# A graph network's second layer: the adjacency matrix cast to float16 in DRAM during the first layer, and loaded transposed

## The chip, the cores and the metric

The kernel runs on one core of a Trainium2 chip. The metric is the device time of one execution in microseconds (us). Three executions of a kernel are timed, and one more is profiled; durations come from the profiled one.

## The reference

There are N = 4096 nodes with 256 features, and a 4096 x 4096 adjacency matrix of float32 zeros and ones (no ones beyond those drawn; the diagonal is added in the first layer). Cut to what matters:

```
def layer0(x, adj):                                   # 8 heads of 64
    a = maximum(adj, eye)
    q, k, v = (einsum('nd,hdk->hnk', x, W) for W in (Wqs, Wks, Wvs))
    s = einsum('hqk,hmk->hqm', q, k) / 8 + 0.01 * eye - 1e16 * (1 - a)
    return einsum('hqm,hmk,hko->qo', softmax(s), v, Wo)

def layer1(h, adj):
    deg = sum(adj, axis=1, keepdims=True) + 1e-5
    neigh = (adj / deg) @ h
    return relu(neigh @ W_neigh.T + b_neigh + h @ W_self.T + b_self)

x = layernorm(x + layer0(x, adj))
return layernorm(x + layer1(x, adj))
```

## The kernel before, in words

All instructions are placed by hand: each engine has its own program, and semaphores tie them together. The kernel has four stages.

The first makes K, V and Q planes from x. Keys and values stay in SBUF as pairs of float16 numbers, a high and a low part (`kstack`, `vstack`).

The second stage is the heads. T = 32 tiles of 128 query rows, H = 8 heads each, make 256 slots; `slot(t, h)` is written once for each engine. For a head the 4096 columns are four chunks of 1024. TensorE computes scores (L534), VectorE adds the mask and takes the maximum (L955), ScalarE takes the exponential (L758). The probabilities must be transposed before they meet the values. Chunks 0 and 1 are transposed by TensorE (L554). Chunks 2 and 3 (`CROSS`) are split into a high and a low float16 plane, by ScalarE (L765) and GpSimd (L448, L454), and SyncE starts four DMA transposes a head, 128 x 1024 elements each, into `crossT` (L314, L318). TensorE uses them at L574 and the others at L565. GpSimd also makes the next tile's mask `addmask` from pieces of the adjacency rows that SyncE loads to `flank` (L264, L442), in the slots of head 5 and 6. SyncE's queue also holds loads of q (L281) and of x, and the store of the first layer's rows (L322).

The third stage, the linear part, is the first layer norm's end and the products with both 256 x 256 matrices, in float32 (L660, L669). Its result g = h W_neigh^T is kept as a high and a low float16 part, `gsplit`. Because the product with W_neigh is taken first, the aggregation that follows is adj @ g.

The fourth stage is the aggregation, tile after tile of 128 rows:

- SyncE loads the tile's rows of `adj` in float32, 2 MB, into one of two buffers (`adj32`, which lie over `addmask` and `flank`; L390, L394, L405);
- ScalarE converts them to float16 (`adj16`) and sums the row for the degree (L834 for the first two tiles, in eight pieces within the linear stage; L860 after);
- TensorE transposes 32 blocks of 128 x 128 against `ident16` into PSUM (L690), and ScalarE and VectorE copy them back to SBUF as `adjT` (L867, L1106);
- TensorE multiplies each block by 512 columns, the high and low part of g side by side, into one bank of PSUM (L701);
- ScalarE scales the low half (L873), VectorE adds the high half (L1112) and does the bias, relu, residual and second layer norm (L1120 to L1136) with ScalarE's square root (L878); SyncE stores the tile (L410).

The transposes of tile t + 1 are written between the quarters of tile t:

```
for k in range(4):
    if not (last and i == 1):
        turn_adj(t + 1, 1 - i, k)
    if k == 0 and not first:
        pe.wait_ge(neigh_ready, t - 1)
    aggregate(t, i, k)
```

Of the kernel before, what the change touches and what calls it, by code (L numbers as in the profile page):

```python
# [21 lines left out]
def gnn_two_layers(nc, x, adj, Wks, Wqs, Wvs, Wo, W_neigh, b_neigh, W_self, b_self, out):  # L22
# [36 lines left out]

    with ExitStack() as ctx:  # L60
# [33 lines left out]
        adj32 = [addmask[:, :], flank[:, :]]  # L94
# [29 lines left out]
        gsplit = vflat[:, 0:2 * T * D].rearrange("p (t s d) -> p t s d", t=T, s=2)  # L124
        adj16 = [vflat[:, 2 * T * D + i * N:2 * T * D + (i + 1) * N] for i in range(2)]
        adjT = [vflat[:, 2 * T * D + (2 + i) * N:2 * T * D + (3 + i) * N] for i in range(2)]
# [28 lines left out]
        deg_raw = [carve(5990 + i, 1) for i in range(2)]  # L155
        deg_part = [carve(5992 + NC * i, NC) for i in range(2)]
        ident16 = carve(6016, P // 2).bitcast(F16)
# [22 lines left out]
        def head(t, h, k):  # L180
# [29 lines left out]
        adj1_loaded = [sem(f"adj1_loaded_{i}") for i in range(2)]  # L210
# [4 lines left out]
        eps_ready, bias_ready, ident16_ready = sem("eps_ready"), sem("bias_ready"), sem("ident16_ready")  # L215
# [5 lines left out]
        adj16_ready, adjT_made, adjT_by_act, adjT_by_dve = (  # L221
            sem("adj16_ready"), sem("adjT_made"), sem("adjT_by_act"), sem("adjT_by_dve"))
        agg_done, agg_lo_ready, deg_part_ready, deg_raw_ready, inv_deg_ready, neigh_ready, z_step = (
            sem("agg_done"), sem("agg_lo_ready"), sem("deg_part_ready"), sem("deg_raw_ready"),
            sem("inv_deg_ready"), sem("neigh_ready"), sem("z_step"))
# [5 lines left out]
        out_rows = out.rearrange("(t p) d -> t p d", p=P)  # L231

# [15 lines left out]
        def _(sp):  # L248
# [139 lines left out]

            sp.wait_ge(masked_ready, T * H * NC)
            sp.dma_start(adj32[0], adj_rows[0]).then_inc(adj1_loaded[0], 16)  # L390
# [3 lines left out]
            sp.dma_start(adj32[1], adj_rows[1]).then_inc(adj1_loaded[1], 16)  # L394
            store_tile(T - 1)
            sp.wait_ge(y_stored, 16 * T)
            sp.dma_start(h32[:, T - 1, :], scratch_rows[T - 1]).then_inc(y_last_loaded, 16)
            def next_adj(t2):
                for i in range(2):

                    if isinstance(t2, int) and t2 == 0:
                        sp.wait_ge(deg_part_ready, NC * (i + 1))
                    else:
                        sp.wait_ge(adj16_ready, 2 * t2 + i - 1)
                    sp.dma_start(adj32[i], adj_rows[2 * t2 + i + 2]).then_inc(adj1_loaded[i], 16)  # L405

            def store_out(t2):
                for i in range(2):
                    sp.wait_ge(out_ready, 2 * t2 + i + 1)
                    sp.dma_start(out_rows[2 * t2 + i], o_tile[i]).then_inc(out_stored[i], 16)  # L410

            next_adj(0)
            with sp.Fori(1, T // 2 - 1) as t2:
                next_adj(t2)
                store_out(t2 - 1)
            store_out(T // 2 - 2)
            store_out(T // 2 - 1)
# [5 lines left out]
        def _(pool):  # L423
# [61 lines left out]
        def _(pe):  # L485
# [188 lines left out]
            def turn_adj(t, i, k):  # L674

                if k == 0:
                    if isinstance(t, int) and t < 2:
                        pe.wait_ge(deg_part_ready, NC * (t + 1))
                    else:
                        pe.wait_ge(adj16_ready, t - 1)  # L680
# [513 lines left out]
```

## Time and profile before

| | us |
|---|---|
| median of three executions (2913.53 to 2917.3) | 2915.1 |
| profiled execution, its own time | 2916.43 |
| its span, first to last instruction | 2914.6 |
| TensorE busy in the span | 2853.4 (98%) |
| VectorE, ScalarE, GpSimd busy | 2302.2, 2285.7, 1490.6 |
| granted TensorE clock, mean | 0.997 of full |
| bytes moved by DMA | 460.88 MB |

The span is what the trace covers; the profiled execution took 1.8 us more than it. Line numbers such as L701 are those of the kernel before. PE is TensorE's matmul, PEld its weight load, DVE VectorE, ACT ScalarE, POOL GpSimd, SP SyncE; a q behind a name is that engine's instruction queue.

### The profile page before, as it was taken

To read this page: it belongs to the slowest core of one execution; us is meant where nothing else is said; L and a number is where in the kernel's file an instruction comes from. 1 tells how busy PE (TensorE), PEld (TensorE's weight loads), DVE (VectorE), ACT (ScalarE), POOL (GpSimd) and SP (SyncE) were. 2 spreads that over 40 slices of the span, in tenths; PEclk is the share of its full clock that TensorE was granted. 3 is DMA by queue.
4 is the path that set the end of the run, shared out by engine and by line. 5 is a ranking of instruction groups with operands and counts; after the bars stand their busy time and mean duration, and the time that the engine had idled before them with its cause. 6 is when DMAs were issued, how large, how long until landed. Compare 5 with 4: busy or idle time off the path is not lost.

```text
span 2914.6 us, 81852 instructions
## 1 busy us (share of the span) xinstructions
PE 2853.4 (98%) x27656; PEld 2097.4 (72%) x27656; DVE 2302.2 (79%) x4839; ACT 2285.7 (78%) x3970; POOL 1490.6 (51%) x904
## 2 busy tenths in 40 slices
PE   8999999999999999999999999999999999999999
PEld 4447777777777777777777777777777777745555
DVE  2368888888888888888888888888888888845555
ACT  3258888888888888888888888888888888845654
POOL 0016666666666666666666666666666666500000
PEclk9999999999999999999999999999999999999999
DMA  6628877777777777777777777777777777655674
GB/s 196 152 54 156 151 156 155 156 155 155 153 151 151 151 153 152 151 153 153 155 155 155 156 156 156 157 152 151 150 147 150 151 153 154 123 185 190 262 262 153
DMA packets 1206276, 460.88 MB, mean 158 GB/s; under 512 B 1161936, under 2 KB 1183696, under 8 KB 1200080
## 3 DMA queue, kind: packets, MB, share of 16 engines
q1 hardware_dynamic: 1206224, 460.23, 72.0%
q8 instruction: 27, 0.44, 0.1%
q14 instruction: 25, 0.20, 0.0%
HBM read 166.46 MB, written 16.78 MB: 63 GB/s over the span
## 4 chain that ended last, share of the span: by engine, by line
PE 86%; SPq 4%; DMA 3%; DVE 2%; issue 2%; POOL 2%; ACT 1%; DVEq 0%; POOLq 0%; ACTq 0%
PE banks L534 26%; PE banks L565 14%; PE banks L574 13%; PE banks L554 13%; PE banks L701 8%; PE banks L509 4%; PE banks L591 2%; PE banks L690 2%; PE banks L669 2%; SPq L318 2%; DMA flank<-in_adj_dram 2%; PE banks L518 1%; SPq L314 1%; DVE addmask L940 1%; POOL prob L454 1%
## 5 line engine op out<-in xcount | busy, mean ns | idle before, releaser
L955 DVE CUSTOM_DVE_ANT_0 prob<-banks,addmask 128x1024 f32<-128x1024 f32 x1024 | 1245.5, 1219 | 256.7 <-PE banks L534 166.6
L758 ACT ACTIVATE prob<-prob,neg_max 128x1024 f32<-128x1024 f32 x1024 | 1168.4, 1153 | 25.1 <-DVE neg_max L962 24.6
L454 POOL TENSOR_TENSOR prob<-prob,flank 128x1024 f16<-128x1024 f32 x512 | 1095.6, 2140 | 128.5 <-ACT flank L765 88.3
L448 POOL CAST flank<-prob 128x1024 f16<-128x1024 f32 x256 | 265.3, 1036 | 868.5 <-ACT prob L758 865.3
L967 DVE TENSOR_TENSOR probT<-banks,probT 128x512 f16<-128x512 f32 x1024 | 676.0, 681 | 31.5 <-ACT probT L770 31.5
L534 PE MATMUL banks<-kstack,q_hi 128*128 128x512 f16 x2048 | 609.4, 379 | 30.2 <-DVE chunk_max L955 28.3
L534 PE MATMUL banks<-kstack,q_lo 128*128 128x512 f16 x2048 | 609.1, 379 | 0.0
L565 PEld LDWEIGHTS banks<-vstack,probT 128*128 128x128 f16 x8192 | 510.7, 98 | 127.4 <-issue 10.3
L565 PE MATMUL banks<-vstack,probT 128*128 128x128 f16 x8192 | 583.8, 219 | 3.2 <-DVE probT L967 2.7
L770 ACT ACTIVATE probT<-banks 128x512 f16<-128x512 f32 x1024 | 555.1, 597 | 33.5 <-PE banks L554 1.0
L574 PE MATMUL banks<-vstack,crossT 128*128 128x128 f16 x8192 | 541.8, 219 | 4.0 <-DMA crossT<-prob 4.0
L574 PEld LDWEIGHTS banks<-vstack,crossT 128*128 128x128 f16 x8192 | 500.9, 98 | 57.8 <-DMA crossT<-prob 5.1
L554 PE MATMUL banks<-ident,prob 128*128 128x128 f32 x4096 | 534.4, 273 | 1.5 <-ACT prob L758 1.5
L554 PEld LDWEIGHTS banks<-ident,prob 128*128 128x128 f32 x4096 | 438.9, 140 | 1.9 <-ACT prob L758 1.7
L534 PEld LDWEIGHTS banks<-kstack,q_lo 128*128 128x128 f16 x2048 | 200.4, 98 | 241.7
L776 ACT ACTIVATE row_low<-banks,inv_sum 128x64 f32<-128x64 f32 x256 | 80.3, 314 | 259.1 <-PE banks L565 259.1
L765 ACT ACTIVATE flank<-prob 128x1024 f16<-128x1024 f32 x256 | 271.5, 1061 | 2.2 <-DMA crossT<-prob 2.2
L534 PEld LDWEIGHTS banks<-kstack,q_hi 128*128 128x128 f16 x2048 | 177.0, 98 | 101.3 <-DVE chunk_max L955 39.9
L701 PE MATMUL banks<-vstack 128*128 128x512 f16 x1024 | 241.2, 379 | 0.0
L758 ACT ACTIVATION_READ_ACCUMULATOR prob<-prob,neg_max 128x1 f32 x1024 | 208.7, 204 | 0.0
L442 POOL TENSOR_SCALAR addmask<-flank 128x1024 f32<-128x1024 f32 x128 | 132.8, 1046 | 58.5 <-DMA flank<-in_adj_dram 55.8
L701 PEld LDWEIGHTS banks<-vstack 128*128 128x128 f16 x1024 | 95.0, 98 | 91.6
(80 smaller groups left out, 1594.8 us busy)
## 6 DMA issues: line engine op xcount, KB each, us to landing
flank<-in_adj_dram SPq DMA_DIRECT2D x128, 512.0 KB, 4.3
addmask<-in_adj_dram SPq DMA_DIRECT2D x16, 2048.0 KB, 7.6
flank<-in_adj_dram SPq DMA_DIRECT2D x16, 2048.0 KB, 9.6
q_planes<-vstack SPq DMA_DIRECT2D x8, 1024.0 KB, 5.9
q_hi<-q_planes SPq DMA_DIRECT2D x128, 64.0 KB, 2.4
q_lo<-q_planes SPq DMA_DIRECT2D x128, 64.0 KB, 2.3
kstack<-vstack SPq DMA_DIRECT2D x16, 512.0 KB, 8.1
crossT<-flank SPq DMA_TRANSPOSE x512, 3.3
```

The lines of the kernel that those rows point to most:

```text
L448: pool.tensor_copy(high_plane[:, 1, :], prob[:, h % 2, 3 * CHUNK:N]).then_inc(plane_high_ready[1], 1)
L454: pool.tensor_tensor(low_plane(h, i), prob[:, h % 2, first:first + CHUNK], high_plane[:, i, :], ALU.subtract).then_inc(plane_low_ready[i], 1)
L534: mm = pe.matmul(score_ps[c % 2][:, b, :], q[:, h, :], kstack[:, h, c * CHUNK + b * SUB:c * CHUNK + (b + 1) * SUB], start=(part == 0), sto ...
L554: mm = pe.transpose(bank_of(s)[:, b * P:(b + 1) * P], prob[:, h % 2, m * P:(m + 1) * P], ident[:, :])
L565: mm = pe.matmul(av_ps, probT[:, s % NPT, b, part, :], vstack[:, h, s * BS + b, :], start=(s == 0 and b == 0 and part == 0), stop=(s == 2 ...
L574: mm = pe.matmul(av_ps, crossT[:, i, part, b, :], vstack[:, h, CROSS[i] * CB + b, :], start=False, stop=False)
L701: mm = pe.matmul(banks[:, 4 + i, :], adjT[i][:, m * P:(m + 1) * P], gsplit[:, m].rearrange("p s d -> p (s d)"), start=(m == 0), stop=(m == ...
L758: act.activation(cols, cols, ACT.Exp, bias=neg_max[:, h % 2:h % 2 + 1], accum_out=chunk_sum[:, h % 2, c:c + 1]).then_inc(exp_ready, 1)
L765: act.activation(high_plane[:, 0, :], prob[:, h % 2, 2 * CHUNK:3 * CHUNK], ACT.Copy).then_inc(plane_high_ready[0], 1)
L770: act.activation(probT[:, s % NPT, :, 0, :], bank_of(s).rearrange("p (b q) -> p b q", b=BS), ACT.Copy).then_inc(hi_ready, 1)
L955: dve.tensor_tensor_reduce(prob[:, h % 2, cols], score_ps[c % 2].rearrange("p b n -> p (b n)"), addmask[:, cols], 1.0, LOWEST, ALU.add, AL ...
L967: dve.tensor_tensor(probT[:, s % NPT, :, 1, :], bank_of(s).rearrange("p (b q) -> p b q", b=BS), probT[:, s % NPT, :, 0, :], ALU.subtract). ...
```

## The change

During the heads GpSimd starts, at the beginning of each slot, one DMA that reads 16 rows of `adj` in DRAM and writes them as float16 to a new DRAM tensor `adj16`: an eighth of a tile per head, 256 in all. Before it starts one, it waits for the one before. In the second layer SyncE loads each tile of `adj16` with one DMA transpose of 128 x 4096 elements straight into `adjT`, which now has four buffers, in the places of `addmask` and `flank`. The first four are started when the last cast has landed and the heads no longer use these places. The float32 loads, the conversion, the transposes by TensorE and the copies back are gone. The degree is no longer summed by ScalarE: two columns of ones stand behind the high part of g, so that a column of the product is the row's sum, and the product is two matmuls a block, of 258 and 256 columns, into two banks.

```diff
+    adj16 = nc.dram_tensor("adj16", [N, N], F16, kind="Internal").ap()
-        adj32 = [addmask[:, :], flank[:, :]]
+        NT = 4
+        adjT = [(addmask, flank)[i // 2][:, (i % 2) * N // 2:(i % 2 + 1) * N // 2].bitcast(F16).rearrange(
+            "p (m q) -> p m q", q=P) for i in range(NT)]
...
+        DW = D + 2
+        gsplit = vflat[:, 0:T * (D + DW)].rearrange("p (t n) -> p t n", t=T)
+        g_hi, g_ones, g_lo = gsplit[:, :, 0:D], gsplit[:, :, D:DW], gsplit[:, :, DW:DW + D]
...
+            sp.wait_ge(adj_cast, 16 * T * H)
             sp.wait_ge(masked_ready, T * H * NC)
-            sp.dma_start(adj32[0], adj_rows[0]).then_inc(adj1_loaded[0], 16)
             sp.wait_ge(mask_ready, T * NC)
             for i in range(2):
                 sp.wait_ge(crossed[i], 32 * T * H)
-            sp.dma_start(adj32[1], adj_rows[1]).then_inc(adj1_loaded[1], 16)
+            for i in range(NT):
+                sp.dma_start_transpose(adjT[i], adj16_rows[i]).then_inc(adjT_loaded[i], 16)
+
+            def next_adj(quad, i):
+                sp.wait_ge(agg_done, NT * quad + i + 1)
+                sp.dma_start_transpose(adjT[i], adj16_rows[NT * quad + i + NT]).then_inc(adjT_loaded[i], 16)
+
+            def store_out(quad, i):
+                sp.wait_ge(out_ready, NT * quad + i + 1)
+                sp.dma_start(out_rows[NT * quad + i], o_tile[i % 2]).then_inc(out_stored[i % 2], 16)
+            ...
+            with sp.Fori(1, T // NT - 1) as quad:
+                for i in range(NT):
+                    next_adj(quad, i)
+                    if i < 2:
+                        store_out(quad - 1, i + 2)
                     else:
+                        store_out(quad, i - 2)
...
+            PH = P // H
+            def cast_adj(t, h):
+                rows = slice(h * PH, (h + 1) * PH)
+                pool.dma_start(adj16_rows[t][rows, :], adj_rows[t][rows, :], max_dma_last_dim=8192
+                               ).then_inc(adj_cast, 16)
+            cast_adj(0, 0)
+            def cast_next(t, h):
+                wait_apart(pool, adj_cast, 16 * (t * H + h + 1))
+                if h + 1 < H:
+                    cast_adj(t, h + 1)
+                elif not isinstance(t, int) or t + 1 < T:
+                    cast_adj(t + 1, 0)
+
             def slot(t, h):
                 g1, h1, _ = head(t, h, 1)
                 more = later(t, 0) and (not isinstance(t, int) or t + 1 < T)
+                if later(t, 0):
+                    cast_next(t, h)
                 if live(g1):
                     plane_high(g1, h1)
                     plane_low(g1, h1, 1)
...
+            def aggregate(t, i):
+                hi, lo = banks[:, 4 + 2 * (i % 2), 0:DW], banks[:, 5 + 2 * (i % 2), 0:D]
+                for m in range(T):
+                    pe.matmul(hi, adjT[i][:, m, :], gsplit[:, m, 0:DW], start=(m == 0), stop=(m == T - 1))
+                    mm = pe.matmul(lo, adjT[i][:, m, :], g_lo[:, m, :], start=(m == 0), stop=(m == T - 1))
+                mm.then_inc(agg_done, 1)
             pe.wait_ge(g_lo_ready, T)
+            pe.wait_ge(ones_ready, 1)
+            def quad_of(quad, first=False):
+                for i in range(NT):
+                    t = NT * quad + i
+                    pe.wait_ge(adjT_loaded[i], 16 * (quad + 1))
+                    if not (first and i < 2):
+                        pe.wait_ge(neigh_ready, t - 1)
+                    aggregate(t, i)
...
             def degree(t, i):
+                dve.wait_ge(agg_done, t + 1)
+                dve.tensor_scalar(deg[i], banks[:, 4 + 2 * i, D:D + 1], DEG_EPS, None, ALU.add).then_inc(deg_ready, 1)
+                dve.wait_ge(deg_ready, t + 1)
                 dve.reciprocal(inv_deg[i], deg[i]).then_inc(inv_deg_ready, 1)
...
+            def tile(t, i, stored):
+                degree(t, i)
+                neighbours(t, i)
+                add_and_relu(t, i)
+                normalise(t, i, stored)
```

## Rows read from the trace of the kernel before

**Rows 1.** The page: its busy line, chain by engine and by line

```profile
PE 2853.4 (98%) x27656; PEld 2097.4 (72%) x27656; DVE 2302.2 (79%) x4839; ACT 2285.7 (78%) x3970; POOL 1490.6 (51%) x904
PE 86%; SPq 4%; DMA 3%; DVE 2%; issue 2%; POOL 2%; ACT 1%; DVEq 0%; POOLq 0%; ACTq 0%
```

**Rows 2.** Stages: us, busy us (instructions) by engine, clock, DMA share, GB/s

```profile
206.00:2546.00 2340.00, 2308.47 (x24813) 1809.64 (x24812) 2033.67 (x4224) 2012.43 (x3596) 1478.83 (x889) 1.00 0.76 152
2567.30:2630.60 63.30, 63.30 (x192) 30.25 (x193) 32.59 (x91) 28.88 (x79) 0.00 (x0) 0.98 0.34 134
2630.60:2908.90 278.30, 278.18 (x2048) 157.07 (x2045) 149.47 (x381) 161.82 (x156) 0.00 (x0) 1.00 0.61 226
```

**Rows 3.** The chain in order of time (start, us): aggregation, then heads

```profile
2635.00 1.73 PE banks L701 x8
2637.17 1.73 PE banks L701 x8
2900.15 8.65 PE banks L701 x40
...
1500.20 0.89 PE banks L574 x16
```

**Rows 4.** In order of time: the linear stage's end and the kernel's tail

```profile
2630.41 2.42 PE L690 MATMUL banks<-prob,vstack 128*128 128x128 f16 x40
2631.36 0.41 DVE L1071 TENSOR_TENSOR vstack<-banks,vstack 128x256 f16<-128x256 f32 x1
2908.82 0.47 ACT L873 ACTIVATE prob<-banks,prob 128x256 f32<-128x256 f32 x1 [3.92 <-PE banks L701]
2912.04 0.41 DVE L1136 TENSOR_SCALAR prob<-prob 128x256 f32<-128x256 f32 x1
```

**Rows 5.** Groups by line: the degree's two instructions (count, busy us, mean ns)

```profile
L1098 DVE TENSOR_SCALAR prob<-prob 128x1 f32<-128x1 f32 x32 | 4.9, 154 | 3.2
L1100 DVE RECIPROCAL prob<-prob 128x1 f32<-128x1 f32 x32 | 5.3, 164 | 1.1
```

**Rows 6.** SyncE's instructions, ns min/median/max: a DMA transpose, an output store

```profile
L314 SPq DMA_TRANSPOSE crossT<-flank x512: 1231/1239/2348, 199.8 to 2546.1; - x171
L410 SPq DMA_DIRECT2D out_dram<-prob x32: 332/355/367, 2649.5 to 2912.5; - x32
```

**Rows 7.** DMA issues: count, KB each, median us from issue to landing

```profile
flank<-in_adj_dram SPq DMA_DIRECT2D x128, 512.0 KB, 4.3
crossT<-prob SPq DMA_TRANSPOSE x512, 3.2
out_dram<-prob SPq DMA_DIRECT2D x32, 128.0 KB, 1.7
kstack<-x_plus_attention SPq DMA_DIRECT2D x3, 1024.0 KB, 10.1
```

**Rows 8.** DMA from 1497.5 to 1499 us, while transposes run: busy tenths, GB/s

```profile
DMA  9999999999999999975346799999999999999999
GB/s 225 164 198 198 259 205 171 218 239 225 164 184 205 177 177 191 178 151 110 69 96 130 164 198 212 218 225 225 239 232 198 212 225 191 205 184 232 225 205 191
```

**Rows 9.** DMA from 1500.7 to 1502.3 us, 256-byte reads of DRAM alone

```profile
DMA  3544513677765431001336667875653000000024
GB/s 128 173 115 96 122 38 90 160 179 160 160 154 116 96 71 26 13 0 38 90 83 141 147 147 186 198 160 128 135 109 64 13 0 0 0 0 0 13 58 96
```

**Rows 10.** Four slots of the heads, columns as in rows 2

```profile
1040.04:1048.83 8.79, 8.79 (x99) 6.87 (x97) 8.30 (x18) 7.83 (x15) 5.32 (x4) 1.00 0.64 123
1002.74:1011.52 8.78, 8.78 (x98) 6.87 (x97) 7.64 (x17) 7.82 (x15) 5.32 (x3) 1.00 0.75 148
1020.75:1031.26 10.51, 10.51 (x106) 8.39 (x105) 8.44 (x19) 7.82 (x15) 5.31 (x4) 1.00 0.90 185
1066.39:1076.95 10.56, 8.96 (x99) 6.87 (x97) 9.64 (x18) 7.84 (x15) 6.32 (x4) 1.00 0.81 166
```

**Rows 11.** GpSimd in order of time, [idle before <-releaser]

```profile
1048.83 1.04 POOL L448 CAST flank<-prob 128x1024 f16<-128x1024 f32 x1 [3.07 <-ACT prob L758]
...
1066.39 1.04 POOL L448 CAST flank<-prob 128x1024 f16<-128x1024 f32 x1 [0.33 <-ACT prob L758]
1067.58 2.14 POOL L454 TENSOR_TENSOR prob<-prob,flank 128x1024 f16<-128x1024 f32 x1
1070.33 1.04 POOL L442 TENSOR_SCALAR addmask<-flank 128x1024 f32<-128x1024 f32 x1 [0.61 <-DMA flank<-in_adj_dram]
```

**Rows 12.** In order of time: a transpose's issue, its use, and VectorE's L940

```profile
1054.97 1.29 SPq L318 DMA_TRANSPOSE crossT<-prob  x1
1060.15 1.06 PE L574 MATMUL banks<-vstack,crossT 128*128 128x128 f16 x16
1067.77 2.10 DVE L940 TENSOR_TENSOR addmask<-addmask,diag_floor 128x128 f32 x1
```

More of the change, by code:

```diff
@@ L671, in _ @@
                     mm.then_inc(linear_made, 1)
[L674 to L680, printed above, removed]
-                if not (isinstance(t, int) and t == 0):
-                    if k == 0:
-                        pe.wait_ge(adjT_by_act, t)
-                    else:
-                        pe.wait_ge(adjT_by_dve, 3 * t + k - 3)
-                bank = banks[:, k, :].bitcast(F16)
-                for b in range(8):
-                    m = 8 * k + b
-                    mm = pe.transpose(bank[:, b * P:(b + 1) * P], adj16[i][:, m * P:(m + 1) * P],
-                                      ident16[:, :])
-                mm.then_inc(adjT_made, 1)
@@ L694, in aggregate @@
-            def aggregate(t, i, k):
-                if k == 0:
-                    pe.wait_ge(adjT_by_act, t + 1)
-                else:
-                    pe.wait_ge(adjT_by_dve, 3 * t + k)
-                for b in range(8):
-                    m = 8 * k + b
-                    mm = pe.matmul(banks[:, 4 + i, :], adjT[i][:, m * P:(m + 1) * P],
-                                   gsplit[:, m].rearrange("p s d -> p (s d)"),
-                                   start=(m == 0), stop=(m == T - 1))
-                if k == 3:
-                    mm.then_inc(agg_done, 1)
@@ L707, in _ @@
-            pe.wait_ge(hT_ready, T)
-            pe.wait_ge(ident16_ready, 1)
-            for k in range(4):
-                turn_adj(0, 0, k)
-            pe.wait_ge(g_lo_ready, T)
-            def pair(t2, first=False, last=False):
-                for i in range(2):
-                    t = 2 * t2 + i
-                    for k in range(4):
-                        if not (last and i == 1):
-                            turn_adj(t + 1, 1 - i, k)
-                        if k == 0 and not first:
-                            pe.wait_ge(neigh_ready, t - 1)
-                        aggregate(t, i, k)
@@ L723, in _ @@
-            pair(0, first=True)
-            with pe.Fori(1, T // 2 - 1) as t2:
-                pair(t2)
-            pair(T // 2 - 1, last=True)
+            def aggregate(t, i):
[4 more added lines that the diff above has]
+                mm.then_inc(agg_done, 1)
@@ new lines, in _ @@
+            pe.wait_ge(g_lo_ready, T)
+            pe.wait_ge(ones_ready, 1)
+            def quad_of(quad, first=False):
+                for i in range(NT):
+                    t = NT * quad + i
[3 more added lines that the diff above has]
+                    aggregate(t, i)
+            quad_of(0, first=True)
+            with pe.Fori(1, T // NT) as quad:
+                quad_of(quad)
@@ L878, in deviation @@
                 act.activation(std1[i], mean_var1[i][:, 1:2], ACT.Sqrt, bias=eps_col).then_inc(std1_ready, 1)
[L880 to L882 removed]
+            with act.Fori(0, T // 2) as t2:
                 for i in range(2):
[L884 to L901 removed]
+                    scale_low(2 * t2 + i, i)
+                    deviation(2 * t2 + i, i)
         @block.vector
```

146 lines of the change are left out of this document (29 added, 117 removed).

## The prediction

> **What bounds the kernel now.** I read the page's busy line and chain first. TensorE is busy for 98% of the span and carries 86% of the chain [rows 1]; the reader should see one bound engine, and what matters is what each stage gives TensorE to do. So next come the stages [rows 2]. In the heads TensorE is busy for 2308.5 of 2340 us, in the linear stage and the aggregation for all of it: 63.3 and 278.3 us. ScalarE and VectorE are at 162 and 149 us of the aggregation's 278, DMA at 0.61. So removing their work there gives nothing; removing TensorE's does.
>
> The chain in order of time shows what that work is [rows 3]: eight matmuls of 512 columns take 1.73 us (216.3 ns each), and the next eight start 2.17 us after. Between them lie eight transposes: 0.44 us. A tile is four of these, 8.69 us; 32 make 278. Float16 matmuls of 128 columns, each with a weight load of its own, run at 0.89 us for 16, 55.6 ns each, so 55 ns are enough for a pair of load and matmul.
>
> **TensorE's part.** A transpose of 128 columns goes and one matmul of 512 columns becomes two, of 258 and 256, with two weight loads. From 55.6 ns at 128 columns and 216.3 at 512 [rows 3] a column costs 0.418 ns and a matmul 2.0 ns besides: 109.9 ns and 109.1 ns. A tile is 32 x 219.0 = 7.01 us, and 32 tiles 224.2 us. The two loads hide: 55.6 ns is enough for a load and its matmul, and there are 109 for each.
>
> Before, the transposes of tile 0 (32 x 55.6 ns) covered the wait for the last of g: they start at 2630.41, and VectorE's last L1071 ends at 2631.77 [rows 4]. Now TensorE stands for these 1.4 us and some 0.05 for the semaphore. So the last matmul ends at 2630.4 + 1.4 + 224.2 = 2856.0, against 2908.8: 52.8 us less. The tail from there is 5.8 us [rows 2, 4]; in it the degree, 0.15 + 0.16 us [rows 5] and semaphores, now lies on the path, as it is read from the product: +0.5. The linear stage is all TensorE [rows 2], so that ScalarE's conversions in it go without gain. Sum for the second layer: -52.3 us.
>
> **The loads keep up, I judge.** A tile is now one DMA transpose of 1 MB, against 7.01 us of TensorE. The trace has none that reads DRAM, and none so large. A transpose of 256 KB out of SBUF holds SyncE for 1.24 us [rows 6], four of them 4.96, and with the store's 0.36 [rows 6] 5.3 us a tile. While such transposes run, the DMA engines show busy for nearly all of the time at some 205 GB/s [rows 8], which is 5.1 us for 1 MB; the 128 KB store adds some 0.6 at that rate. That is 5.7 us, below 7.01. As for DRAM as the source: reads of 256-byte pieces of DRAM (q) show around 160 GB/s at a busy share of 0.7 [rows 9], some 229 GB/s when busy, no slower than pieces out of SBUF. The lower bound is the rate of the aggregation's plain traffic, 226 GB/s at share 0.61 [rows 2], or 2.8 us. The upper bound is the slowest large load of rows of 1 KB, 10.1 us [rows 7], though four of these were in flight together. I take 5.1, the nearest kind. Four tiles are loaded under the linear stage's 63 us; so the time of 28 loads at T each matters only if 14 + 28 T exceeds 224, that is T over 7.5 us.
>
> The Trainium skill speaks against the source: "DMA: Bandwidth & Descriptors", section "Why small descriptors are slow (HBM only)", says that descriptors of 256 bytes pay some 27% overhead on HBM that SBUF-to-SBUF traffic does not. Laid on top of 5.1 us that estimate is 6.5 us, plus the store about 7.1, at the edge of TensorE's 7.0 and still under 7.5; the rate in [rows 9] shows no such loss.
>
> **The rest of a tile** is a chain after its last matmul: from L873's start to L1136's end 3.6 us [rows 4], plus 0.5 for the degree, 4.1 of 7.0. The store of tile t - 2 now stands behind tile t + 4's transpose on SyncE and in the rings, so it lands about 5.0 + 0.4 + 1.7 = 7.1 us after tile t's last matmul, and VectorE's output of tile t waits for it (two output buffers). VectorE then starts tile t + 1 some 0.5 us late, and that wait does not add up, since the period stays 7.0. TensorE wants those banks only when tile t + 3 starts. I cost it at nothing; without this slack of two tiles it would be 0.5 us a tile.
>
> **The heads: 256 casts.** What is added is one DMA of 256 KB read and 128 KB written, its issue on GpSimd, and GpSimd's wait for the cast before. That cast is a whole slot old, so this wait ends at once; behind it on GpSimd are L448 and L454, for which SyncE's transposes wait, and the masks. The trace has no DMA from GpSimd. For the issue, SyncE's store of 0.36 us is the low bound [rows 6]; the high one is the 1.24 us of a transpose's many pieces doubled, 2.5. I take 1.1. In most slots GpSimd idles for 3.07 us before L448 [rows 11], and this covers even 2.5. In the slot after the two masks it idles 0.33 and then 0.61 us [rows 11], 0.94 in all: 0.16 us uncovered, 5 us for 31 tiles. At 2.5 it is 48, were none of it slack.
>
> For the DMA engines: 384 KB at some 350 GB/s, a mask piece's kind of traffic, is 1.1 us a slot; the low bound is the 256 KB read alone, 0.75, the high one 2.3, at the transposes' rate with reads and writes both counted. The slots already vary by as much [rows 10]: at a DMA share of 0.64 a slot takes 8.79 us and at 0.75 8.78 us, one us more of DMA work at no cost; at 0.90 TensorE is still busy for all of 10.51. A transpose issued at 1054.97 and landed 3.2 us on is used at 1060.15 [rows 7, 12], a slack of 2.0 us. I cost the traffic at 0.
>
> One thing may be gained. In a mask slot TensorE loses 1.6 us [rows 10]: VectorE's L940 takes 2.1 us beside GpSimd's L454 [rows 11, 12]. GpSimd shifted by the cast's issue may leave it free. At most the heads' whole idle time, 31.5 us [rows 2], comes back; I count none.
>
> **Sum.** -52.3 + 5 = -47.3 us. The profiled execution took 2916.4 us, 1.8 beyond its span and 1.3 above the median. Its own time would be 2869, the median 2868.
>
> **The rivals.**
>
> A. *The loads become the bound.* T above 7.5 us: the aggregation is 14 + 28 T. At T = 8.5 it is 252, 28 more than forecast: 2896. For it: no transpose from DRAM in the trace, a source of rows 8 KB apart, and the skill's overhead. Against it: [rows 6, 8, 9]. It ends on the other side of before only past T = 9.4.
>
> B. *The mask slots lose.* GpSimd's issue is 2 us and more, or the mask's third piece (4.3 us, with GpSimd already waiting 0.61 us for it [rows 7, 11]) lands later beside the cast. One us for each of 31 tiles: 2868 + 26 = 2894.
>
> C. *Slower: the casts hold up the heads' transposes.* They share the DMA engines; if a cast's large pieces hold each engine long enough that `crossT` lands more than 2.0 us late, TensorE stands at L574 in every slot. The deciding point is 52 / 248 = 0.21 us a slot beyond the slack. At 0.4 us beyond it: +99, less 52, is 2962. For it: a share of 0.76 [rows 2] goes to 0.88 or, at the high bound, to 1.0. Against it: [rows 10].
>
> D. *No gain in TensorE.* Were the doubled weight loads not hidden, two loads and two matmuls a block would take up to 8.7 us a tile, as now: 2915. Only the untried mix of 258 columns speaks for it; [rows 3] speaks against.
>
> E. *The shifted GpSimd frees L940.* Half the heads' idle time, 16 us, comes back: 2852.
>
> **How the numbers follow.** The forecast has 0.52, E 0.10, A 0.11, B 0.11, C 0.13, D 0.03. The likeliest is 2868. From the low bound of the issue with E's gain, 2868 - 5 - 16 = 2847, up to A and B at their worked values and a little beyond, 2905, the range holds 0.82 or so. A measurement of this kernel can tell 0.2%, about 6 us, from no change: that leaves D, the ends of A and B, and C's mild form in the middle. Faster 0.82, same 0.04, slower 0.14.
>
> **What would show it.** Right: two matmuls a block about 219 ns apart with no waits for `adjT` after tile 0; a last matmul some 53 us earlier behind the same heads; transposes from DRAM issued every 7 us and landing within about 7; slots of 8.8 us in the heads, and L574 without waits. Wrong: TensorE idle before the aggregation's matmuls with a DMA as releaser (A); longer waits before L442 or L955 once a tile (B); L574 or L955 waiting for `crossT` (C); a period of blocks above 219 ns without waits (D).

## The result, and the profile after

| kernel | median, us | runs | ratio to before |
|---|---|---|---|
| before | 2915.05 | 2912.4 to 2918.4 (12) | 1 |
| changed | 2922.57 | 2915.9 to 2927.3 (12) | 1.0025, interval 1.0017 to 1.0032 |

The changed kernel is 0.25% slower; 2868 was forecast. Its profiled execution took 2919.6 us with a span of 2918.0, 3.4 us more than the span before.

The page's busy line, and its chain by engine:

```profile
PE 2816.0 (97%) x27656; PEld 2136.1 (73%) x27656; DVE 2225.9 (76%) x4741; ACT 2147.1 (74%) x3862; POOL 1612.2 (55%) x1160
PE 63%; SPq 13%; DMA 10%; POOL 5%; issue 4%; ACT 2%; DVE 1%; POOLq 0%; DVEq 0%; ACTq 0%
```

Against [rows 1] TensorE has 37 us less to do, in a span that is longer. SyncE's queue, the DMA engines and GpSimd went from 9% of the chain to 28%: TensorE now waits for transfers and for GpSimd far more than it did.

Where that is, the stages tell, with columns as in [rows 2]: the heads, the linear stage from its first transpose on, the aggregation, the tail.

```profile
206.00:2600.00 2394.00, 2324.11 (x24810) 1808.37 (x24808) 2019.93 (x4224) 2019.23 (x3595) 1598.63 (x1143) 1.00 0.85 163
2617.06:2682.70 65.64, 64.18 (x192) 30.49 (x192) 34.14 (x96) 21.54 (x65) 0.00 (x0) 0.97 0.42 97
2682.70:2911.20 228.50, 228.44 (x2048) 199.60 (x2048) 86.44 (x279) 23.81 (x62) 0.00 (x0) 1.00 0.67 147
2911.20:2918.00 6.80, 0.00 (x0) 0.00 (x0) 2.84 (x9) 0.77 (x2) 0.00 (x0) 0.81 0.06 20
```

The linear stage's first transpose starts at 2617.06, before at 2566.40: the heads lost 50.7 us. From there to the end of the span are 300.9 us, before 348.2: the second layer gained 47.3. The aggregation does its 2048 matmuls without a gap, in 228.5 us against 278.3 [rows 2]. The heads' instructions are as many as before to within a few, and TensorE idles 70 us among them instead of 31.5.

**The second layer** in order of time. Two matmuls of a block follow each other's start by 110 and 120 ns, and there is no wait between them; the only wait is that for the last of g:

```profile
2682.72 0.28 PE L708 MATMUL banks<-vstack,addmask 128*128 128x258 f16 x1 [1.27 <-DVE vstack L1029]
...
2683.18 0.27 PE L708 MATMUL banks<-vstack,addmask 128*128 128x258 f16 x1
2683.29 0.27 PE L709 MATMUL banks<-vstack,addmask 128*128 128x256 f16 x1
2683.41 0.27 PE L708 MATMUL banks<-vstack,addmask 128*128 128x258 f16 x1
```

SyncE's instructions for half of the tiles (ns, minimum, median, maximum, then the landing in us):

```profile
L407 SPq DMA_TRANSPOSE addmask<-adj x14: 4577/4668/4932, 2690.1 to 2868.5; - x14
DMA to landing us min/median/max: 6.6/6.7/7.0
```

A tile's transpose holds SyncE for 4.7 us and lands in 6.7, inside the 7.14 us (228.5 / 32) that TensorE wants for a tile.

**The heads.** The issues by kind (count, KB, median us to landing), and GpSimd's own (ns):

```profile
flank<-in_adj_dram SPq DMA_DIRECT2D x128, 512.0 KB, 4.8
adj<-in_adj_dram POOLq DMA_DIRECT2D x256, 128.0 KB, 4.1
crossT<-flank SPq DMA_TRANSPOSE x512, 3.6
crossT<-prob SPq DMA_TRANSPOSE x512, 3.9
```

```profile
L476 POOL DMA_DIRECT2D adj<-in_adj_dram x256: 529/529/703, 32.6 to 2593.0; - x128
```

GpSimd issues a cast in 0.53 us. Its queue (q0 on the page) has 10.1% of 16 engines' span, which is 2918 x 0.101 / 256 = 1.15 us of all of them for one cast. The mask pieces land 0.5 us later than in [rows 7], `crossT` 0.7 later.

Now the waits (us in total, times, longest), first the changed kernel's, then before's. VectorE's L911 was L955, GpSimd's L453 was L442:

```profile
POOL addmask L453 <- DMA flank<-in_adj_dram: 96.8, 35, 23.5
PEld banks L605 <- DMA crossT<-prob: 70.2, 55, 3.3
DVE prob L911 <- POOL addmask L453: 46.9, 22, 2.8
PE banks L605 <- DMA crossT<-prob: 45.1, 53, 2.8
PE banks L565 <- DVE chunk_max L911: 25.7, 18, 3.3
```

```profile
POOL addmask L442 <- DMA flank<-in_adj_dram: 55.8, 32, 23.2
DVE prob L955 <- POOL addmask L442: 14.3, 14, 2.2
PE banks L574 <- DMA crossT<-prob: 4.0, 2, 2.2
PE banks L534 <- DVE chunk_max L955: 28.3, 20, 2.2
```

GpSimd waits 41 us more for the mask's pieces and VectorE 33 us more for the mask. TensorE's own wait that grew is the one for `crossT` at L605 (L574 before), from 4.0 to 45.1 us; its wait for VectorE at L565 (L534 before) did not, 28.3 and 25.7. These 41 us are as much as the 38 that TensorE idles more in the heads.

**Which slots.** From GpSimd's rows in order of time I took the time between the starts of its cast of `prob` (L448 before, L459 after) in one slot and the next, and its mean over tiles 1 to 30. Column k is the time up to the start in slot k, so column 7 is the length of slot 6, and column 0 that of slot 7:

| us | 0 | 1 | 2 | 3 | 4 | 5 | 6 | 7 | tile |
|---|---|---|---|---|---|---|---|---|---|
| before | 8.88 | 9.22 | 10.51 | 8.78 | 8.78 | 8.79 | 8.78 | 9.91 | 73.66 |
| changed | 9.69 | 9.15 | 10.51 | 8.79 | 8.78 | 8.78 | 9.04 | 10.72 | 75.46 |

Five of eight slots cost what they did. The 1.80 us a tile are in the three columns around the end of a tile: 6 (+0.26), 7 (+0.81) and 0 (+0.81). Column 7, slot 6, is the step in which GpSimd writes the last quarter of the next tile's mask (L453). The kernel counts the pieces from 0, so this is the "third piece" of the prediction and of what follows. The same moment in one tile, in order of time:

```profile
1532.10 0.55 POOL L476 DMA_DIRECT2D adj<-in_adj_dram  x1
1532.65 1.05 POOL L459 CAST flank<-prob 128x1024 f16<-128x1024 f32 x1
1532.88 0.35 SPq L268 DMA_DIRECT2D flank<-in_adj_dram  x1
1533.93 2.35 SPq L318 DMA_TRANSPOSE crossT<-flank  x1
1536.37 2.06 SPq L322 DMA_TRANSPOSE crossT<-prob  x1
1536.41 1.07 PE L605 MATMUL banks<-vstack,crossT 128*128 128x128 f16 x16 [1.25 <-DMA crossT<-prob]
1538.72 1.04 POOL L453 TENSOR_SCALAR addmask<-flank 128x1024 f32<-128x1024 f32 x1 [2.74 <-DMA flank<-in_adj_dram]
1540.23 1.22 DVE L911 CUSTOM_DVE_ANT_0 prob<-banks,addmask 128x1024 f32<-128x1024 f32 x1 [2.37 <-POOL addmask L453]
```

The cast of slot 6 and the mask's third piece (L268, 512 KB) start within a microsecond of each other. The piece takes 5.6 us to land, GpSimd idles 2.74 us for it where it idled 0.61 [rows 11], VectorE 2.37 for the mask. The two transposes that SyncE issues next take 2.35 and 2.06 us of it instead of 1.24. The whole slot, to hold against the last of [rows 10] (TensorE there 8.96 of 10.56, share 0.81):

```profile
1532.65:1543.19 10.54, 9.16 (x97) 6.51 (x96) 7.64 (x17) 7.88 (x15) 6.81 (x5) 1.00 0.92 163
1514.89:1523.68 8.79, 8.79 (x99) 6.88 (x97) 7.72 (x17) 7.83 (x15) 5.78 (x4) 1.00 0.75 149
```

The second line is an ordinary slot with its cast: 8.79 us, TensorE busy for all of it. The slot of [rows 10] was a long one: its 10.56 us stand above the mean of 9.91 in column 7 before.

What follows the late piece is told by the chain in order of time (start, us), of the same tile:

```profile
1532.88 5.56 DMA flank<-in_adj_dram
1538.72 0.10 POOL addmask L453
1539.73 2.13 POOL prob L465
1541.93 4.17 DMA crossT<-prob
1546.14 1.07 PE banks L605 x16
```

GpSimd makes the mask, then the low plane that stands behind it (L465); the plane's transpose starts late, and TensorE waits for it at L605, in slot 7. So it goes in 20 of 30 tiles of the chain; in 8 it goes from the mask through VectorE to TensorE's L565.

### The profile page after: what moved, and what is told of

Same layout as the page of the kernel before. It is cut to its first block, busy times and chain, and to the rows that moved or that the text cites. A ratio compares the mean times of both kernels' runs of the same rounds, so it can differ in the third digit from the quotient of the medians.

```text
span 2918.0 us, 82573 instructions
## 1 busy us (share of the span) xinstructions
PE 2816.0 (97%) x27656; PEld 2136.1 (73%) x27656; DVE 2225.9 (76%) x4741; ACT 2147.1 (74%) x3862; POOL 1612.2 (55%) x1160
## 3 DMA queue, kind: packets, MB, share of 16 engines
q0 software_dynamic: 12288, 33.57, 10.1%
## 4 chain that ended last, share of the span: by engine, by line
PE 63%; SPq 13%; DMA 10%; POOL 5%; issue 4%; ACT 2%; DVE 1%; POOLq 0%; DVEq 0%; ACTq 0%
PE banks L565 17%; PE banks L605 10%; PE banks L596 9%; PE banks L585 9%; DMA flank<-in_adj_dram 5%; SPq L322 5%; DMA crossT<-prob 4%; PE banks L708 4%; SPq L318 4%; PE banks L709 4%; PE banks L540 4%; POOL prob L465 4%; SPq L285 3%; PE banks L700 2%; PE banks L622 2%
## 5 line engine op out<-in xcount | busy, mean ns | idle before, releaser
L911 DVE CUSTOM_DVE_ANT_0 prob<-banks,addmask 128x1024 f32<-128x1024 f32 x1024 | 1245.5, 1219 | 316.6 <-PE banks L565 201.2
L465 POOL TENSOR_TENSOR prob<-prob,flank 128x1024 f16<-128x1024 f32 x512 | 1094.5, 2138 | 145.7 <-ACT flank L764 107.2
L459 POOL CAST flank<-prob 128x1024 f16<-128x1024 f32 x256 | 264.5, 1033 | 745.9 <-ACT prob L757 723.0
L565 PE MATMUL banks<-kstack,q_hi 128*128 128x512 f16 x2048 | 609.5, 379 | 27.6 <-DVE chunk_max L911 25.7
L565 PE MATMUL banks<-kstack,q_lo 128*128 128x512 f16 x2048 | 609.2, 379 | 0.0
L605 PE MATMUL banks<-vstack,crossT 128*128 128x128 f16 x8192 | 544.8, 220 | 45.3 <-DMA crossT<-prob 45.1
L605 PEld LDWEIGHTS banks<-vstack,crossT 128*128 128x128 f16 x8192 | 499.1, 98 | 112.2 <-DMA crossT<-prob 70.2
L565 PEld LDWEIGHTS banks<-kstack,q_lo 128*128 128x128 f16 x2048 | 200.4, 98 | 241.7
L565 PEld LDWEIGHTS banks<-kstack,q_hi 128*128 128x128 f16 x2048 | 176.5, 98 | 100.1 <-DVE chunk_max L911 41.3
L453 POOL TENSOR_SCALAR addmask<-flank 128x1024 f32<-128x1024 f32 x128 | 132.2, 1039 | 96.8 <-DMA flank<-in_adj_dram 96.8
L476 POOL DMA_DIRECT2D adj<-in_adj_dram x256 | 136.8, 534 | 0.0
L708 PE MATMUL banks<-vstack,addmask 128*128 128x258 f16 x512 | 114.6, 273 | 1.3 <-DVE vstack L1029 1.3
```

Of the source, the lines that this page charges most:

```text
L459: pool.tensor_copy(high_plane[:, 1, :], prob[:, h % 2, 3 * CHUNK:N]).then_inc(plane_high_ready[1], 1)
L465: pool.tensor_tensor(low_plane(h, i), prob[:, h % 2, first:first + CHUNK], high_plane[:, i, :], ALU.subtract).then_inc(plane_low_ready[i], 1)
L565: mm = pe.matmul(score_ps[c % 2][:, b, :], q[:, h, :], kstack[:, h, c * CHUNK + b * SUB:c * CHUNK + (b + 1) * SUB], start=(part == 0), sto ...
L605: mm = pe.matmul(av_ps, crossT[:, i, part, b, :], vstack[:, h, CROSS[i] * CB + b, :], start=False, stop=False)
L708: pe.matmul(hi, adjT[i][:, m, :], gsplit[:, m, 0:DW], start=(m == 0), stop=(m == T - 1))
L911: dve.tensor_tensor_reduce(prob[:, h % 2, cols], score_ps[c % 2].rearrange("p b n -> p (b n)"), addmask[:, cols], 1.0, LOWEST, ALU.add, AL ...
```

## The experiments

The theories at the outset. *Data*: what costs is the casts' traffic. *Issue*: it is GpSimd's 0.53 us ahead of its own work. Within the first, *load*: a busier set of DMA engines makes everything later, wherever the cast lies. *Place*: only casts that lie beside the mask's third piece cost, since they make it late. Each ratio is to runs of before on the same chip, whose medians were 2914.65 to 2915.37.

### The casts away, their data away, and the casts alone

`no_casts` issues none. `thin_casts` issues all 256 as they are, of 512 columns of 4096. `casts_only` has the old second layer.

```
thin_casts:  pool.dma_start(adj16_rows[t][rows, 0:SUB], adj_rows[t][rows, 0:SUB], ...)
both:        sp.dma_start_transpose(adjT[i], adj_half_rows[i][:, 0:N])  # float32 rows read as halves
no_casts:    cast_adj(0, 0), cast_next(...) and SyncE's wait for adj_cast are gone
casts_only:  before, plus adj16, cast_adj and cast_next
```

The first two leave out the whole float16 copy or seven eighths of it, and so aggregate other numbers, with transposes of the same size: the aggregation of `no_casts` takes the same 228.4 us as that of the changed kernel.

> Leaves out all 256 casts; the second layer's DMA transposes read instead the first 4096 half words of each row of the float32 adjacency, so the aggregation works on other numbers of the same size. Both theories (the DMA engines shared with the casts; GpSimd delayed by issuing them) say that the heads are as before: the linear stage's first transpose at about 2566 us in place of 2617, a span of 2915 - 47 = 2868, a time of 2870. If the heads stay 51 us long, the loss comes from elsewhere in the change (the other places of the buffers, the code).

> As no_casts, but GpSimd issues its 256 casts with 512 of the 4096 columns each: the waits and the issues stay, an eighth of the bytes moves. If the data on the DMA engines is what costs, nearly all of the 51 us comes back: 2870 to 2876. If GpSimd's issue (0.53 us each in the changed kernel) and its later L459 cost, the time stays at 2915 to 2922.

> The kernel before with the casts added in GpSimd's slots and nothing else; the float16 copy is not read. Both theories: the heads take 51 us more and the second layer stays, 2915 + 51 = 2966 (2955 to 2975). Less than 2930 would mean that casts and the new second layer hurt only together.

| | median, us | ratio |
|---|---|---|
| no_casts | 2865.9 | 0.9831 (0.9816 to 0.9846) |
| thin_casts | 2867.0 | 0.9836 (0.9820 to 0.9851) |
| casts_only | 2967.3 | 1.0182 (1.0166 to 1.0197) |

The change is two parts that nearly add up: the second layer by itself gains 49.5 us, the casts by themselves cost 52.0, and the sum is +2.5 where the whole is +7.5. The issue theory falls: 256 issues of an eighth of the data cost 1 us. It is the data.

### One cast moved out of the late slots

`moved_casts` has six casts, none in slots 6 and 7.

```
-            PH = P // H
+            PIECES = ((0, 16), (16, 16), (32, 16), (48, 32), (80, 32), (112, 16))
-                if later(t, 0):
+                if later(t, 0) and h < NP:
```

> The changed kernel with the same bytes cast in six DMAs a tile instead of eight, issued in the slots of heads 0 to 5 (16, 16, 32, 32, 16, 16 rows) and none in the slots of heads 6 and 7, where the tile period grew from 72.4 to 74.8 us. If the collision is one of place, with the mask's third piece and the low planes' transposes, the time is 2868 to 2878. If the DMA engines are short over the whole tile, the loss moves to other slots and the time stays above 2900; with 32 rows at once in the slots of heads 2 and 3 their transposes may land over 2.0 us late, and then these slots grow beyond 8.79.

2937.2 us, ratio 1.0083 (1.0069 to 1.0097): a clear miss, slower than the change itself. The time between the slots' starts says why: column 4 is 10.05 instead of 8.78, and columns 7 and 0 are no better than 10.42 and 9.22. Slot 3's cast has 32 rows:

```profile
1509.40 0.52 POOL L478 DMA_DIRECT2D adj<-in_adj_dram  x1
1510.08 1.28 SPq L322 DMA_TRANSPOSE crossT<-prob  x1
1516.37 1.07 PE L607 MATMUL banks<-vstack,crossT 128*128 128x128 f16 x16 [1.14 <-DMA crossT<-prob]
```

A cast of 32 rows takes 5.6 us to land (16 rows: 3.6 here), and the transpose behind it is used 6.3 us after its issue and still 1.14 late. So 16 rows fit in this slot and 32 don't: this is my rival C, in one slot of eight. The same 32 rows in slot 2 cost nothing (column 3 is 8.78); there, by the rows in order of time, the products with Wo lie ahead of the use.

### Thin or whole by slot

In these the second layer reads half words of float32 rows, as in `thin_casts`, and only some casts have all columns. `thin_in_0_5` has thin casts in slots 0 to 5, `thin_in_6_7` in 6 and 7; `whole_in_5`, `whole_in_7` and `whole_in_0_4` have whole ones in the slots they name alone.

```
cols = slice(0, SUB) if h in (7, 0) else slice(0, N)   # thin_in_6_7: piece h goes out in slot h - 1
thin_in_0_5: h not in (7, 0);  whole_in_5: h != 6;  whole_in_7: h != 0;  whole_in_0_4: h in (6, 7, 0)
```

> As thin_casts (the second layer reads half words of the float32 rows), but only the casts issued in the slots of heads 6 and 7 are cut to an eighth of their bytes; those of heads 0 to 5 are whole. The heads' slot times say that only slots 6 and 7 and the step to the next tile lose, so nearly all of the 51 us is back: 2866 to 2874. If instead the DMA engines are short over a whole tile, so that the loss only shows where the slack is smallest, a part stays: 2880 to 2900.

> The other half: whole casts only in the slots of heads 6 and 7. By place the full loss stays, 2912 to 2922; by total load only a quarter of the bytes is left and the time is under 2885.

> As thin_casts, with the cast issued in the slot of head 5 whole and the other seven of a tile cut to an eighth. Theory now: the whole casts of heads 0 to 5 hurt only through the last of them; it holds back SyncE's transposes in that slot, so that the load of the mask's third piece is issued 0.7 us later, as in thin_in_6_7 (9.2 us after L459 of slot 5 in place of 8.5). Then this one cast a tile gives nearly all of thin_in_6_7's loss over thin_casts: 2895 to 2905. The rival, load over the whole tile, says a sixth of it: 2867 to 2876.

> As whole_in_5, with the cast issued in the slot of head 7 the whole one. The step from a tile's last slot to the next grew by 0.4 to 0.8 us in all runs with whole casts there; alone it should give 31 x 0.3 to 0.8 us: 2876 to 2892. If it needs the late mask before it, 2867 to 2872.

> As whole_in_5, with the casts issued in the slots of heads 0 to 4 whole, five eighths of all bytes. By place they are free: 2865 to 2872. By total load they give more than half of the 51 us: 2890 and more.

| | whole casts in | median, us | over thin_casts | column 7 | column 0 | piece 3 issued | its mask |
|---|---|---|---|---|---|---|---|
| thin_casts | none | 2867.0 | | 9.75 | 9.00 | 8.61 | 13.66 |
| whole_in_0_4 | 0 to 4 | 2876.6 | +10 | 9.79 | 9.24 | 8.64 | 13.73 |
| whole_in_7 | 7 | 2884.7 | +18 | 9.69 | 9.57 | 8.61 | 13.60 |
| whole_in_5 | 5 | 2895.4 | +28 | 10.53 | 9.05 | 9.20 | 14.47 |
| thin_in_0_5 | 6, 7 | 2903.2 | +36 | 10.13 | 9.51 | 8.63 | 14.05 |
| thin_in_6_7 | 0 to 5 | 2904.8 | +38 | 10.57 | 9.51 | 9.23 | 14.48 |
| changed | all | 2922.6 | +56 | 10.72 | 9.69 | 9.20 | 14.69 |
| no_casts | | 2865.9 | -1 | 9.89 | 8.93 | 8.50 | 13.10 |

The last two columns are means over 29 tiles, in us after the start of GpSimd's cast of `prob` in slot 5: when SyncE issues the mask's third piece, and when L453 starts on it. The halves failed both theories: each kept 36 to 38 of the 56 us, so neither place 6 and 7 alone nor a share of the load explains it. The single slots go further. Five whole casts a tile in slots 0 to 4 cost 10 us, one in slot 5 costs 28. I had looked a slot too late. The third piece stands last in SyncE's queue, behind a load of x, four of q and four transposes, with some 0.3 us or less between one and the next. A whole cast in slot 5 lengthens the first of these, the load of x, and everything behind it goes out 0.7 us later (the piece at 9.20 instead of 8.50). Its issue (ns, minimum, median, maximum) before and in the changed kernel:

```profile
L327 SPq DMA_DIRECT2D y_tile<-in_x_dram x31: 337/338/533, 322.0 to 2531.5; - x31
L331 SPq DMA_DIRECT2D y_tile<-in_x_dram x31: 355/984/1279, 325.4 to 2586.3; - x31
```

The four transposes between it and the piece take what they took, 1.23 to 1.29 us. A cast in slot 6 doesn't delay the issue (8.63) but runs beside the piece: issue to mask takes 5.42 us, 5.05 with thin casts and 4.60 with none. Both delays meet in one wait, so that halves need not add. Slot 7's loss is another: column 7 stays at 9.69, column 0 goes from 9.00 to 9.57.

### The cast behind the plane, and fewer casts at the end of a tile

`cast_after_high` issues the cast behind L459 instead of ahead of it. The others are complete kernels with seven casts.

```
cast_after_high: cast_next(t, h) stands between plane_high and plane_low
none_in_6:       (48, 32) in PIECES, so slot 2 casts 32 rows; none in slot 6
none_in_5_6:     as that, and slot 5's cast is issued in slot 3, behind the first plane_low
none_in_5_6_7:   as that, and slot 7's cast is issued in slot 4, behind the first plane_low
```

> The changed kernel with each cast issued behind L459 instead of in front of it, some 3.5 us later in the slot, so that it runs beside the transposes of the first low plane (used 2.5 us after they land) and not of the second one (2.0). In the slots of heads 0 to 5 nothing changes. In that of head 6 the cast now starts together with the mask's third piece, which VectorE waits for: if the piece is what costs, 2915 to 2935; if the second low plane's transposes are, 2875 to 2895.

> The changed kernel with seven casts a tile, none in the slot of head 6 and 32 rows at once in that of head 2, where in the run with moved casts 32 rows cost nothing (8.78 us; the product with Wo lies in front of the use of its transposes). By place: slot 6 is back at its old time, the step to the next tile may keep its 0.8 us, so 2872 to 2895. By total load: 2905 and more.

> The changed kernel, complete, with seven casts a tile and none in the slots of heads 5 and 6: 16 rows each in those of heads 0, 1, 4 and 7, 32 rows at once in that of head 2, and two casts of 16 rows in that of head 3, the second behind the first low plane. If the late third piece is the cause, its mask is made as early as before (13.1 us after L459 of slot 5) and the time is 2868 to 2885. If the total load is, 2895 and more.

> The changed kernel, complete, all casts in the slots of heads 0 to 4: 16 rows in 0 and 1, 32 in 2, twice 16 in 3 and in 4. If the cast of slot 7 was what none_in_5_6 (2878) still lost, this is faster: 2868 to 2874. If the second cast in slot 4 delays SyncE's queue ahead of the third piece, as that of slot 5 did, it is no better: 2876 to 2890.

| | median, us | ratio | column 7 | column 0 | piece 3 issued | its mask |
|---|---|---|---|---|---|---|
| cast_after_high | 2910.6 | 0.9987 (0.9978 to 0.9996) | 10.88 | 9.03 | 9.06 | 14.31 |
| none_in_6 | 2898.3 | 0.9952 (0.9939 to 0.9964) | 10.46 | 9.30 | 9.22 | 13.94 |
| none_in_5_6 | 2878.1 | 0.9871 (0.9853 to 0.9888) | 9.95 | 9.19 | 8.49 | 13.07 |
| none_in_5_6_7 | 2893.3 | 0.9930 (0.9917 to 0.9944) | 10.39 | 9.11 | 9.11 | 13.90 |

Issuing a microsecond later takes back 12 us and was inconclusive: column 0 recovers, column 7 does not. Without the cast in slot 6 the piece is issued as late as in the changed kernel (9.22). Without the one in slot 5 as well, mask and column 7 are at the values of a kernel without casts. And `none_in_5_6_7`, meant to be better still, was 15 us worse: slot 4's second cast, issued late in that slot, makes the piece late (9.11) as slot 5's own did, here by a transpose ahead of the load of x, whose issue takes 1.83 us on average instead of 1.23.

### The mask made late without any cast

If the theory is right, a late third piece costs the same with no cast in the kernel. Both start from `no_casts`.

```
late_piece:    for _ in range(24): sp.nop(nofuse=True)          # before next_piece(t + 1, 3)
late_piece_2:  wait_apart(sp, plane_high_ready[1], g2 + 1)      # before next_piece(t + 1, 3)
```

> As no_casts (2866), with 24 empty instructions on SyncE in front of the load of the mask's third piece, so that only this load is issued later, by about 1 us (before: 8.5 us after L459 of slot 5), and no transposes meet a cast; the transposes behind it on SyncE are held back by as much, if they come that early. If the late mask of the third piece is what slot 6 pays for, the loss per tile is 0.3 us or more: 2875 to 2900. If the late transposes of the low planes are, and the piece has slack, 2864 to 2870.

> As no_casts (2866). Empty instructions did not delay the load of the mask's third piece (late_piece: 8.51 us after L459 of slot 5, as before), so now this load waits for the next head's L459, which the transpose behind it on SyncE waits for anyway. The piece should be issued about 1.3 us later, near 9.9 us, and its mask made near 14.4 (before 13.1; in the changed kernel 14.7), with no cast in the way of any transpose. If the late mask is what costs, slot 6 grows by 0.5 us or more on average and the time is 2880 to 2905. If the late transposes are, and the mask has slack, 2864 to 2872.

`late_piece` was 2866.7 us (0.9824, 0.9809 to 0.9839), but its 24 empty instructions put off nothing: the piece goes out at 8.51, the mask starts at 13.10. The trace has no record of them; SyncE's records are as many, kind by kind, as in `no_casts`. The run says nothing of the theory, nor of what an empty instruction costs.

`late_piece_2` waits for a later event. The piece goes out at 10.16 and the mask starts at 14.72, in the changed kernel 14.69. It took 2908.1 us, ratio 0.9978 (0.9969 to 0.9988): 42 us more than `no_casts`. Column 7 is 11.02. In order of time:

```profile
1450.97 1.04 POOL L454 TENSOR_SCALAR addmask<-flank 128x1024 f32<-128x1024 f32 x1 [2.61 <-DMA flank<-in_adj_dram]
1452.49 1.22 DVE L908 CUSTOM_DVE_ANT_0 prob<-banks,addmask 128x1024 f32<-128x1024 f32 x1 [2.25 <-POOL addmask L454]
1453.79 0.60 PE L562 MATMUL banks<-kstack,q_hi 128*128 128x512 f16 x2 [1.23 <-DVE chunk_max L908]
```

With no cast beside it, GpSimd waits for the piece, VectorE for the mask, and TensorE, whose score banks VectorE has not read, for VectorE. Columns 6 and 7 together are 19.80 us, in the changed kernel 19.76, in `no_casts` 18.71: the late piece alone is enough for what slots 5 and 6 lose. The way from the mask to TensorE is not the same, though. Here it leads through VectorE in 20 of 21 tiles of the chain; in the changed kernel, mostly through the low plane and its transpose to L605. Column 0 is 9.03 here and 9.69 there, so slot 7's loss is not in this run.

### Seven casts out of the way

```
PIECES = ((0, 16), (16, 16), (32, 16), (48, 16), (64, 32), (96, 16), (112, 16))
if later(t, 0) and h < 5:
    cast_next(t, h + (h > 1) + (h > 3))        # at the slot's start
if later(t, 0) and h in (1, 3):
    cast_next(t, h + (h > 1) + 1)              # behind the first plane_low
```

> The changed kernel, complete, no casts in the slots of heads 5, 6 and 7: 16 rows in 0, twice 16 in 1, 32 in 2, twice 16 in 3, 16 in 4. In none_in_5_6_7 (2893) the second cast of slot 4 delayed the third piece (9.1 us after L459 of slot 5); without it the piece should be issued near 8.6 and the time be 2867 to 2878. If the time stays above 2885, the cause of that run's loss is another.

2870.4 us (2869.8 to 2871.1), ratio 0.9851 (0.9834 to 0.9867). The whole of adj is cast, all in slots 0 to 4: one cast at the start of slot 4, two in slots 1 and 3, 32 rows in slot 2, nothing in 5 to 7. The slots are those of before (column 7 is 9.91, column 0 8.95, a tile 73.77), the piece goes out at 8.48. The waits:

```profile
POOL addmask L453 <- DMA flank<-in_adj_dram: 52.3, 30, 23.3
DVE prob L915 <- POOL addmask L453: 10.7, 10, 2.3
PE banks L609 <- DMA crossT<-prob: 6.5, 9, 2.0
```

The same stretch of the heads in four kernels: `no_casts`, `one_in_4`, the changed kernel, `late_piece_2` (columns as in [rows 2]):

```profile
206.00:2540.00 2334.00, 2303.75 (x24737) 1806.50 (x24735) 2030.43 (x4215) 2004.75 (x3582) 1474.79 (x886) 1.00 0.76 152
```

```profile
206.00:2540.00 2334.00, 2301.50 (x24701) 1800.89 (x24699) 2025.74 (x4211) 2005.34 (x3580) 1580.67 (x1107) 1.00 0.87 166
```

```profile
206.00:2540.00 2334.00, 2266.03 (x24164) 1761.93 (x24162) 1970.74 (x4119) 1966.59 (x3502) 1560.50 (x1116) 1.00 0.86 164
```

```profile
206.00:2540.00 2334.00, 2275.23 (x24318) 1779.84 (x24316) 1998.09 (x4145) 1973.76 (x3525) 1452.06 (x874) 1.00 0.75 150
```

With the DMA engines at 0.87 TensorE is busy for 2301.5 of 2334 us, at 0.86 for 2266.0, and at 0.75 with only the third piece late for 2275.2. The load is not the cause; what lies beside what is. The 3 us between `one_in_4` and `thin_casts` are what is left of it.

## Why the prediction was wrong

**The bound and the method held.** TensorE set the time of the second layer; a gain there reached the end of the kernel. What failed is the heads.

**The second layer: right, 5 us short.** Forecast -52.3, measured -47.3 in the profiled execution, and 49.5 between the medians of before and `no_casts`. The term that was mis-sized is the block of two matmuls: 223 ns (228.5 us / 1024) instead of 219.0, which is 4.3 us over 1024 blocks. I had drawn a line through 128 and 512 columns. Measured against it, a matmul of about 257 columns costs 2 ns more; where these go the trace does not say. (Rival A's limit was off too: 14 + 28 T passes 271 us at T = 9.2, not 9.4.) The wait for the last of g, 1.27 us, was forecast as 1.4. The tail took 6.8 us where 6.3 was forecast.

**The loads: right, rival A falls.** No transpose of the aggregation made TensorE wait. I took 5.1 us for the megabyte; it holds SyncE for 4.7, about the 4 x 1.24 of [rows 6], and lands in 6.7. The Trainium skill, in "DMA: Bandwidth & Descriptors", section "Why small descriptors are slow (HBM only)", would have made it some 6.5 us; the 4.67 us of issue show no such surcharge against SBUF as the source, while the landing of 6.7 us, with a store in the same rings, can't be told from it. Either is under 7.14.

**The stores: right.** VectorE waited 76.4 us in 26 waits for its output buffers, the longest 3.2 us, and TensorE was busy for 228.44 of 228.50.

**GpSimd's issue: right in kind, half the size.** 0.53 us instead of 1.1, at no cost: `thin_casts`.

**The casts' traffic: the step that failed.** Its size was right (1.1 us forecast, 1.15 measured); its price was "I cost the traffic at 0". It cost 56 us between `thin_casts` and the changed kernel. The slack of 2.0 us I had read in an ordinary slot from [rows 7, 12], and there it holds: columns 1 to 5 have not changed. What I did not do is ask the same in each of the eight slots. [rows 11] already pointed at the weakest: GpSimd waited 0.61 us for the third piece, so whatever delays the piece delays the mask. Of a delay of the mask about two thirds reach the tile, by the runs with no cast in slot 6: 0.84 us gave 0.53 in columns 6 and 7 (`none_in_6`), 1.62 gave 1.09 (`late_piece_2`), both against `no_casts`. In the fourth of [rows 10], the only one with TensorE short of the span, I saw a loss that might come back (E) and not the place where the next would be.

**The rivals.** B is what happened in slots 5 and 6, in mechanism: the third piece later beside the cast. I priced it at 1 us a tile, and columns 6 and 7 did lose 1.07. The mask came 1.6 us later (13.11 to 14.69). I had the piece land later and missed that it is also *issued* later, since the cast of the slot before stretches the load of x ahead of it. C was wrong in slots 0 to 4 for 16 rows and true for 32 (`moved_casts`, 1.27 us a tile). It is also true for 16 rows at the end of a tile: TensorE's 53 waits for `crossT` at L605, 45.1 us, lie in slots 6 and 7, 0.84 and 0.47 us a tile. I had B and C apart, each with a price of its own; they came together, 2867 + 56 = 2923, beyond the range. D fell with the 49.5 us of `no_casts`. E's mechanism is there and its gain is not: where a cast is issued at the start of slot 6, VectorE's L940 has a median of 0.51 us instead of 1.29, in `thin_casts` (L897) and in the changed kernel (L896), but columns 6 and 7 of `thin_casts` are 18.73 us together, in `no_casts` 18.71. The mask is 0.56 us later there, which may have used up the gain.

The Trainium skill's "Issuing engines are not separate DMA queues", also in "DMA: Bandwidth & Descriptors", says that transfers of all issuing engines interleave on the same 16 DMA engines. The traces agree: casts from GpSimd's queue moved SyncE's `crossT` from 3.2 to 3.9 us, and its issue from 1.24 to 2.35 in the row at 1533.93.

**Column 0** is TensorE's wait for `crossT` at L605 in slot 7: 0.47 us a tile in the changed kernel, 0.37 in `whole_in_7`, 0.06 in `no_casts`, `whole_in_5` and `cast_after_high`. The transpose of the low plane that SyncE issues just ahead of slot 7's loads of q lands in 4.25 us in the changed kernel, in 4.21 in `whole_in_7`, and in 3.10 in the other three. So slot 7's cast makes that transpose late.

**What is open.** `whole_in_0_4` and `thin_in_6_7` wait 0.24 us in slot 7 though this transpose lands in 3.1 there; I did not find which transfer is late. Nor do the runs tell whether the late transposes of slot 6 would cost anything with the mask in time, since in every run that has them the mask is late too. And I did not separate how much of `late_piece_2`'s 42 us is the mask and how much its later piece beside slot 6's transposes, one of which takes 2.2 us to issue instead of 1.2.

## What to carry to other kernels

A background transfer is priced at the place where it runs, not by its mean share of the engines: walk through every slot of the loop, look for the transfer whose consumer already waits for it (0.61 us here), and keep the new one away from it and from what is issued ahead of it on the same queue. The same bytes cost 56 us in eight even parts and 3 us in seven that avoid slots 5 to 7, both over `thin_casts`. When a piece moves, look at what it displaces in the queue a slot earlier: three of my placements failed on that.

## What was not expected of the hardware

- What a DMA takes SyncE to issue depends on what else is in flight. A transpose took 1.24 us alone, and 2.35 and 2.06 with a cast and a mask piece beside it; a load of 128 KB took 0.34 us, and 0.98 beside a cast. Everything behind it on the queue goes out later by as much.
- A transposing DMA of 1 MB out of rows of DRAM takes SyncE 4.67 us, no more than four of 256 KB out of SBUF (4.96).
- A cast from float32 to float16 between two places in DRAM costs GpSimd 0.53 us, all DMA engines 1.15 us for 256 KB read, and lands in 3.0 to 5.2.
